# One program for a cross-attention, self-attention and MoE layer: two token streams, heads kept on chip, 32x32 attention tiles

**Profile.** One profiled execution on the slowest core, in us unless ns is written; L12 is line 12 of the kernel. 1 busy time (PEld: TensorE's weight loads), 2 busy tenths in 40 slices (PEclk: granted clock), 3 DMA queues, 4 the chain that ended last, 5 costly groups with the idle time before them and its releaser, 6 DMA issues.

```text
span 920.3 us, 19328 instructions
## 1 busy us (share of the span) xinstructions
PE 843.2 (92%) x7462; PEld 659.7 (72%) x7462; DVE 444.8 (48%) x914; ACT 367.3 (40%) x752; POOL 347.5 (38%) x233
## 2 busy tenths in 40 slices
PE   6989999999999999948988988999889889889998
PEld 4767777777777777736766766788667667677886
DVE  5624444343444434447477385524254773855242
ACT  3213333333333333342564563525215645635340
POOL 3413333344444433016525423444335254234440
PEclk9999999999999999968999988999989999889999
DMA  7203111111111111113321211132423212112311
GB/s 259 69 5 98 48 61 69 52 48 48 48 48 48 48 48 48 59 46 104 112 72 47 93 46 47 68 115 90 166 67 115 69 47 92 46 47 69 115 46 46
DMA packets 28996, 66.14 MB, mean 72 GB/s; under 512 B 3728, under 2 KB 14096, under 8 KB 28816
## 3 DMA queue, kind: packets, MB, share of 16 engines
q1 hardware_dynamic: 28944, 65.42, 21.2%
HBM read 61.15 MB, written 4.26 MB: 71 GB/s over the span
## 4 chain that ended last, share of the span: by engine, by line
PE 35%; DVE 9%; issue 5%; ACT 3%; POOL 2%; POOLq 0%; DVEq 0%; ACTq 0%
PE proj L105 8%; PE proj L106 7%; PE proj L107 7%; PE s L106 2%; PE s L105 2%; PE s L107 2%; PE o L107 2%; PE o L106 2%; PE o L105 2%; ACT k_diag L1093 1%; DVE pr L1310 1%; PE o L1550 1%; PE tr L1480 1%; DVE c_x_hat L1274 1%; PE s L1529 1%
## 5 line engine op out<-in xcount | busy, mean ns | idle before, releaser
L999 POOL TENSOR_TENSOR unit_lo<-raw,unit_hi 128x1024 fp32r<-128x1024 f32 x68 | 166.4, 2463 | 218.9 <-ACT unit_hi L1075 218.9
L105 PE MATMUL proj<-xt_s_hi,unit_hi 128*128 128x512 f32 (+1 forms) x272 | 107.7, 396 | 2.8 <-DVE act_buf L1367 1.5
L106 PE MATMUL proj<-heads_raw,unit_hi 128*128 128x512 f32 (+1 forms) x272 | 104.7, 385 | 0.0
L107 PE MATMUL proj<-xt_s_hi,unit_lo 128*128 128x512 f32 (+1 forms) x272 | 104.6, 385 | 0.0
L1075 ACT ACTIVATE unit_hi<-raw 128x1024 fp32r<-128x1024 f32 x68 | 69.5, 1052 | 62.2 <-PE o L107 46.8
L105 PE MATMUL proj<-ctx_hi,wk_hi 128*128 128x512 f32 x192 | 80.1, 417 | 4.8 <-DVE ctx_lo L602 3.3
L336 POOL TENSOR_SCALAR mask_bias<-mask_raw 128x514 f32<-128x514 uint8 x16 | 10.1, 633 | 193.6 <-DMA mask_raw<-in_mask 193.2
L105 PE MATMUL proj<-wv_hi,ctx_hi 128*128 128x512 f32 x192 | 80.6, 420 | 0.0
L107 PE MATMUL proj<-ctx_hi,wk_lo 128*128 128x512 f32 x192 | 76.9, 400 | 0.0
L107 PE MATMUL proj<-wv_hi,ctx_lo 128*128 128x512 f32 x192 | 76.7, 400 | 0.0
L427 ACT ACTIVATE probs<-probs,exp_bias 128x257 f32<-128x257 f32 x128 | 63.5, 499 | 33.0 <-DVE exp_bias L536 33.0
(11 more groups left out here) (205 smaller groups left out, 1761.8 us busy)
## 6 DMA issues: line engine op xcount, KB each, us to landing
raw<-in_units SPq DMA_DIRECT2D x68, 512.0 KB, 3.5
ctx_raw<-in_ctx_main SPq DMA_DIRECT2D x16, 768.0 KB, 4.3
x_raw<-in_x SPq DMA_DIRECT2D x8, 256.0 KB, 5.1
v_last_now<-vlast_scratch SPq DMA_DIRECT2D x64, 32.0 KB, 1.8
heads_scratch<-heads_t SPq DMA_DIRECT2D x16, 128.0 KB, 1.7
heads_raw<-heads_scratch SPq DMA_DIRECT2D x2, 1024.0 KB, 7.0
res<-in_x SPq DMA_DIRECT2D x8, 256.0 KB, 4.3
out<-y SPq DMA_DIRECT2D x8, 256.0 KB, 3.4
```

The lines of the kernel that those rows point to most:

```text
L105: pe.matmul(out, left[0], right[0], start=first, stop=False)
L106: pe.matmul(out, left[0], right[1], start=False, stop=False)
L107: return pe.matmul(out, left[1], right[0], start=False, stop=last)
L999: pool.tensor_tensor(lo[:, at, :], unit_raw[v], hi[:, at, :].bitcast(F32), ALU.subtract).then_inc(unit_ready, 1)
```

**Starting point.**

- time, median of 3 runs: 919.53 us (917.97 to 920.55)
- the profiled execution, its own time: 922.18 us
- its span: 920.3 us
- mean granted TensorE clock: 0.959
- PE busy: 843.2 us (92%), 7462 instructions
- DVE busy: 444.8 us (48%)
- ACT busy: 367.3 us (40%)
- POOL busy: 347.5 us (38%)
- DMA: 66.14 MB

**Reference program.**

```python
x = x + xattn(layernorm(x), ctx, mask, Wq, Wk, Wv, Wo)      # 257 context keys per batch entry, width 384
x = x + attn(layernorm(x), Wq, Wk, Wv, Wo, bo)              # 32 keys, softmax, denominator + 1e-8
x = x + ffn(layernorm(x), ...)

def ffn(x, n1_w, qkv_w, o_w, n2_w, gate_w, up_w, down_w):
    x = x + causal_attn(rmsnorm(x, n1_w), qkv_w, o_w)
    xn = rmsnorm(x, n2_w)
    gp = softmax(xn @ gate_w.T)                              # 8 experts
    ew = top_k(gp, 2); ew = ew / (sum(ew) + 1e-9)
    return x + (silu(xn @ up_w.T) @ down_w.T) * sum(ew)      # 512 -> 2048 -> 512
```

**Patch.** All runs in one block without a barrier. The heads of the cross attention are split by ACT and POOL into a buffer on chip, pair by pair, and the store to DRAM and the loads are gone. The first projections of the second part stand in PE's order among the work of the last pair. The two halves ("streams") go through output projections and self attentions by turns: while the softmax of one drains, PE's order has the next stream's transposes and values. The nine weight units of that part are loaded and split once for both, in a ring of four; the feed-forward still runs stream by stream with its own loads. Scores and heads of a self attention are 64 matmuls of 32x32 operands each for a group of four heads, into four PSUM banks (`quad`), and the block-diagonal copies are gone. Square sums are derived from the mean and variance. In the cross attention the second set of transposed probabilities uses two of the score banks, and the order in `one_pair` differs a little.

```diff
--- before.py
+++ after.py
@@ -54,16 +54,47 @@
...
-
-
-USE_WO = (0, 16, 32)
-USE_V = (4, 20)
-USE_KQ = (8, 24)
-USE_UP = (36, 44)
-USES = 52 // 2
-AT_USES = (3, 2)
-FREES = 36 // 2
+FFN_UNITS = NU - 9
+LOADS = NU + FFN_UNITS
+RING = 4
...
+PROJ = (tiles("wo", 0, 0) + tiles("wo", 0, 1)[0:2] + tiles("v", 0, 0)[0:2] + tiles("wo", 0, 1)[2:3]
+        + tiles("v", 0, 0)[2:4] + tiles("wo", 0, 1)[3:4]
+        + keys_and_queries(0, 0) + tiles("v", 0, 1) + tiles("wo", 1, 0)
+        + keys_and_queries(0, 1) + tiles("v", 1, 0) + tiles("wo", 1, 1)
+        + keys_and_queries(1, 0) + tiles("v", 1, 1) + tiles("wo", 2, 0)
+        + keys_and_queries(1, 1) + tiles("wo", 2, 1)
+        + [("up", 0, s, j) for s in range(HALVES) for j in range(16)])
...
+QUAD_AT = {use: n for n, use in enumerate(
+    (kind, 4 * g + m) for g in range(len(ATTENTIONS))
+    for kind, m in (("sc", 0), ("sc", 1), ("at", 0), ("sc", 2), ("at", 1), ("sc", 3), ("at", 2), ("at", 3)))}
+QUADS = len(QUAD_AT)
...
+        quad = ps("quad", [P, 4, 512])
+        score_bank = [quad[:, 0, :], quad[:, 1, :], *tr]
+        out_bank = [quad[:, 2, :], quad[:, 3, :]]
...
+        probs_bank = [tr, score_bank[0:2]]
...
+        heads_s = split_pair("heads_s", [P, KC, NB * SEQ])
+        unit_s = [split_pair(f"unit{i}", [P, KC, D]) for i in range(RING)]
+        res = sb("res", [P, TILES, D])
...
-            def store_heads(t, par):
-                q = 2 * t + par
-                sp.wait_ge(heads_ready, q + 1)
-                stand_alone(sp, passed_sp)
-                sp.dma_start(heads_dram[bass.ds(q, 1)].rearrange("o p n -> (o p) n"), heads_t[par][:]
-                             ).then_inc(heads_out[par], 16)
...
+            def low_heads(t, par):
+                q = 2 * t + par
+                pool.wait_ge(heads_hi, q + 1)
+                stand_alone(pool, passed_pool)
+                pool.tensor_tensor(heads_s[1][:, :, bass.ds(64 * q, 64)].rearrange("p g (b i) -> p g b i", b=2),
+                                   heads_t[par][:].rearrange("p (b g i) -> p g b i", b=2, g=KC),
+                                   heads_s[0][:, :, bass.ds(64 * q, 64)].bitcast(F32)
+                                   .rearrange("p g (b i) -> p g b i", b=2), ALU.subtract).then_inc(heads_low, 1)
+
+            def low_unit(u, vs=(0, 1)):
+                hi, lo = unit_s[u % RING]
+                for v in vs:
+                    pool.wait_ge(unit_hi, 2 * u + v + 1)
+                    at = slice(2 * v, 2 * v + 2)
+                    pool.tensor_tensor(lo[:, at, :], unit_raw[v], hi[:, at, :].bitcast(F32), ALU.subtract
+                                       ).then_inc(unit_ready, 1)
+
...
+            def high_heads(t, par):
+                q = 2 * t + par
+                act.wait_ge(heads_ready, q + 1)
+                stand_alone(act, passed_act)
+                act.activation(heads_s[0][:, :, bass.ds(64 * q, 64)].rearrange("p g (b i) -> p g b i", b=2),
+                               heads_t[par][:].rearrange("p (b g i) -> p g b i", b=2, g=KC), ACT.Copy
+                               ).then_inc(heads_hi, 1)
...
+            def add_rows(stage, s, t):
+
+                use, row = ("wo", stage, s, t), HT * s + t
+                to = y[s][:, t, :] if stage == 2 else res[:, row, :]
+                dve.wait_ge(*proj_full(use))
+                if stage == 0 and t == 0:
+                    dve.wait_ge(res_in[s], 16)
+                elif stage == 1:
+                    dve.wait_ge(bo_added, row + 1)
+                chain_r.wait()
+                dve.tensor_tensor(to, proj_out(use)[:], to, ALU.add).then_inc(p_free[PROJ_AT[use] % 2], 1)
+                dve.wait_ge(*proj_free(use))
+                chain_r.step(dve.bn_stats(r_stats[:], to))
+                chain_r.wait()
+                chain_r.step(dve.bn_aggr(r_mean_var[:, row, :], r_stats[:]))
+                chain_r.wait()
+                mean, var = r_mean_var[:, row, 0:1], r_mean_var[:, row, 1:2]
...
+            def softmax(layer, s, m):
+                n = 4 * ATTENTIONS.index((layer, s)) + m
+                grid = quad[:, :, 0:P].rearrange("p a (t j) -> p a t j", t=HT)
+                to = pr[n % 2].rearrange("p (a t j) -> p a t j", a=4, t=HT)
+                flat = pr[n % 2].rearrange("p (n j) -> p n j", j=SEQ)
+                most = r_row_max[:].rearrange("p (a t) -> p a t", a=4)
+                dve.wait_ge(sc_full, n + 1)
+                if layer == 0:
+                    chain_r.step(dve.tensor_reduce(most, grid, AX.X, ALU.max))
+                    chain_r.wait()
+                    dve.tensor_tensor(to, grid, most.unsqueeze(3).to_broadcast([P, 4, HT, SEQ]), ALU.subtract
+                                      ).then_inc(quad_free, 1)
+                else:
+                    dve.tensor_tensor(to, grid, causal[:].unsqueeze(1).unsqueeze(1).to_broadcast([P, 4, HT, SEQ]), ALU.add
+                                      ).then_inc(quad_free, 1)
+                    dve.wait_ge(quad_free, QUAD_AT["sc", n] + 1)
+                    chain_r.step(dve.tensor_reduce(r_row_max[:], flat, AX.X, ALU.max))
+                    chain_r.wait()
+                    dve.tensor_tensor(flat, flat, r_row_max[:].unsqueeze(2).to_broadcast([P, 16, SEQ]), ALU.subtract
+                                      ).then_inc(shifted, 1)
+
+            def softmax_end(layer, s, m):
+                n = 4 * ATTENTIONS.index((layer, s)) + m
+                flat = pr[n % 2].rearrange("p (n j) -> p n j", j=SEQ)
+                dve.wait_ge(exp_ready, n + 1)
+                chain_r.step(dve.tensor_reduce(den[:], flat, AX.X, ALU.add))
+                chain_r.wait()
+                if layer == 0:
+                    chain_r.step(dve.tensor_scalar(den[:], den[:], DEN_EPS, None, ALU.add))
+                    chain_r.wait()
+                chain_r.step(dve.reciprocal(r_den[:], den[:]))
+                chain_r.wait()
+                chain_r.step(dve.tensor_tensor(flat, flat, r_den[:].unsqueeze(2).to_broadcast([P, 16, SEQ]), ALU.mult))
+                chain_r.wait()
+                wait(dve, at_full, n - 1)
+                dve.transpose(pr_t[n % 2], pr[n % 2]).then_inc(pt_ready, 1)
+
+            def low_attend(layer, s, m):
+                n = 4 * ATTENTIONS.index((layer, s)) + m
+                dve.wait_ge(at_hi, n + 1)
+                at = slice(HALF * s, HALF * s + HALF)
+                dve.tensor_tensor(heads_s[1][:, m, at].rearrange("p (t b i) -> p b t i", t=HT, b=4),
+                                  quad[:, :, 0:P].rearrange("p b (t i) -> p b t i", t=HT),
+                                  heads_s[0][:, m, at].bitcast(F32).rearrange("p (t b i) -> p b t i", t=HT, b=4),
+                                  ALU.subtract).then_inc(quad_free, 1)
+
...
+            def drain(layer, s, stage, nxt_s, with_values):
+
+                low_tile(stage, nxt_s, 0)
+                softmax(layer, s, 3)
+                low_tile(stage, nxt_s, 1)
+                normed(stage, nxt_s, 2)
+                softmax_end(layer, s, 3)
+                low_attend(layer, s, 2)
+                if not with_values:
+                    normed(stage, nxt_s, 3)
+                low_tile(stage, nxt_s, 2)
+                if with_values:
+                    normed(stage, nxt_s, 3)
+                    low_attend(layer, s, 3)
+                    low_tile(stage, nxt_s, 3)
+                else:
+                    low_tile(stage, nxt_s, 3)
+                    low_attend(layer, s, 3)
+
...
+            mask_max(last, 1, 0)
+            mask_max(last, 1, 1)
+            add_rows(0, 0, 0)
+            add_rows(0, 0, 1)
+            copy_pt(last, 1, 0)
+            copy_pt(last, 1, 1)
+            add_rows(0, 0, 2)
+            normed(0, 0, 0)
+            normed(0, 0, 1)
+            finish_heads(last, 1)
+            add_rows(0, 0, 3)
+            add_rows(0, 1, 0)
+            low_tile(0, 0, 0)
+            low_tile(0, 0, 1)
+            normed(0, 0, 2)
+            add_rows(0, 1, 1)
+            low_tile(0, 0, 2)
+            normed(0, 0, 3)
+            low_tile(0, 0, 3)
+            add_rows(0, 1, 2)
             dve.wait_ge(gate_step, 3)
-            dve.tensor_tensor(gate_s[1][:, :, 0:NE], shared.gate_raw[:], gate_s[0][:, :, 0:NE].bitcast(F32), ALU.subtract
-                              ).then_inc(gate_step, 1)
+            dve.tensor_tensor(gate_s[1][:, 0:KC * NE], gate_raw[:].rearrange("p c n -> p (c n)"),
+                              gate_s[0][:, 0:KC * NE].bitcast(F32), ALU.subtract).then_inc(gate_step, 1)
+            add_rows(0, 1, 3)
+            dve.wait_ge(const_in, 64)
+
+            normed(0, 1, 0)
+            normed(0, 1, 1)
+            attention(0, 0)
+            drain(0, 0, 0, 1, True)
+            for t in range(HT):
+                add_rows(1, 0, t)
+            normed(1, 0, 0)
+            normed(1, 0, 1)
+            attention(0, 1)
+            drain(0, 1, 1, 0, True)
+            for t in range(HT):
```

(424 more changed lines are left out.)

1215 lines of the change are left out of this document (583 added, 632 removed).

**After the run.** The edit saved 4.8% of the run time.

| | before | after |
|---|---|---|
| time, median | 919.9 us (917.97 to 920.55, 4 runs) | 875.27 us (873.15 to 877.79, 4 runs) |
| ratio | | 0.9517, 95% interval 0.9491 to 0.9544 |
| span of the profiled execution | 920.3 us | 873.1 us |
| mean granted clock | 0.959 | 0.982 |
| DMA | 66.14 MB | 52.80 MB |

The account below looks back on a forecast made before the run. PE was taken to bound the kernel, 843.2 of 920.3 us busy. The sum was 391 + 4 for the last pair + 425 of full-speed work + 8 for the tiles + 34 of losses = 862 us, 80% range 840 to 886.

Parts of the forecast that it names:

- PE bounds the kernel; the large matmuls stay: Whole kernel: PE is the limit, 843.2 of 920.3 us busy, and the change keeps all of the large matmuls.
- The transition's wait goes: Between 391 and 415 us, with 9.8 us of PE work in 24 us: most of the wait is removed.
- 34 us stay, of which 28 us are waits and the end and 6 us lowered clock: Losses left: drains, banks, transition, end and lowered clock, 34 us in place of some 80 and of the transition.
- drains, banks and transition: Waits left: 3 us for each of four drains, 4 us for the four banks, 6 us at the transition.
- The end: End of the kernel, where the last additions and stores trail: 6 us stay.
- the tiles' price: Self attentions' scores and heads: 4,096 instructions of 32x32 at 11 ns cost 45 us, 8 us more, perhaps less.
- the pace of the large matmuls: Behind the transition: a 512-wide matmul costs 0.227 us, the equivalent of 1,656 of them 376 us.
- The half clock: Around the remaining gaps behind the cross attention: 6 us of lowered clock stay.
- The cross attention: Up to about 391 us: solid PE work, left as it is in the sum.
- The way to end slower: 32x32 tiles do not overlap: 4,096 instructions at 40 ns cost 127 us more, about 970 us; chance of slower 0.05.

**Why the prediction was right, and where it missed.**

**The main cause.** The kernel got 44.6 us faster (919.9 to 875.3) because PE, the limit throughout, waits far less at the seams between the parts. Behind the cross attention PE's idle time fell from 62.3 to 28.0 us. The clock was at its 1.2 GHz level for 20.5 us there instead of 72.6; PE was busy in 17.7 us of these instead of 51.7, which is worth some 17 us, an estimate of half the difference. Putting back two orders alone, with heads on chip, shared weights and 32x32 tiles all kept, gave 31.8 of the 44.6 us back: with the drains of three self attentions filled by the same stream's projections the kernel took 895.0 us (+19.8), with nothing behind the cross attention started before the last pair's heads were split 884.3 us (+9.0), with both 907.0 us. Of the 19.8 us with the drains put back, 3.8 us are longer waits for instructions, which come with the small tiles (below). For the other 12.8 us there are only traces: in the kernel before, the first projection starts 11.2 us later than in the one with both orders put back, 8.0 us by the path of the barrier (reading the heads back, zeroing buffers, splitting) and 3.2 us because its cross attention ends later. That part wasn't tried alone.

**Lighter side engines: no gain shown.** ACT is busy 84 us less and POOL 50 us less in this part, but splitting five of the units a second time, 23.9 us more on POOL and 10.5 on ACT, cost 2.7 us, within the spread of the runs. So the splitting that the shared weights save was off the path, or nearly. The block-diagonal copies were not put back. In the kernel before, PE waited 11.7 us for those of the probabilities, and no run tells how much of that went with the copies and how much with the order. Of the 44.6 us, 31.8 come with the order and 11.2 with the earlier first projection, so the net rest is 1.6 us; but the new kernel also carries losses that the old one lacks (smaller tiles, waits for instructions, slower large matmuls), so something of the size of these losses made up for them, and what it was stays open.

**"PE bounds the kernel; the large matmuls stay": right.** PE is busy 95% of the new span.

**"The transition's wait goes": right.** Between 391 and 415 us PE now has 22.1 us of work at the full clock, before 9.8 us at 0.76 and 0.50.

**"34 us stay, of which 28 us are waits and the end and 6 us lowered clock": the idle part right in sum by luck, wrong in what it is made of.** PE's idle time behind 386 us came out at 28.0 us. Waits on other engines are only 15.1 us of it (3.6 for a weight unit, 3.1 for normalized rows, the rest in pieces) where the prediction had 22 us for drains, banks and transition. The end takes 3.2 us instead of 6. 9.1 us are the wait for instructions in the bursts, which it did not have.

**The step that failed: the tiles' price.** A self attention's scores and heads are now many matmuls of 32x32, where there were fewer and wider ones against a block-diagonal copy. The prediction took 11 ns for each of 4,096 matmul records from the cross attention's 32-column matmuls, 45 us in all, 8 us more than before. Their busy time came out at 43.2 us, 5.9 more. But they also bring four times the records, and PE's instructions arrive in blocks of 256: in a dense burst PE overtakes them. That is 9.1 us of waits for no other engine, in eight gaps that all end 1.2 to 1.6 us after an instruction packet has landed. Two half-clock stretches of 6.8 us each go with them: one from 531.9 us on, behind three such gaps of 0.8 to 1.4 us and with one of 2.2 us in it, the other from 596.7 us on, which begins inside a gap of 2.2 us. With the scores issued twice, 2,048 records more, the kernel took 941.4 us (+66), and that wait alone rose from 5.8 to 40.3 us on the scores. The bursts of the cross attention gave a fair price for one burst with large matmuls on either side: one in the changed kernel at 453.9 us runs through its 128 records in 1.2 us without a gap. A self attention's drain has several close together. The kernel before already showed the wait, 1.7 us inside the last heads of the cross attention, which ends 1.3 us after an instruction packet; the prediction put it at nothing. The Trainium skill, "Runtime: NRT & Kernel Launch", section "Instruction fetch mechanics", says that instructions are refilled in 16 KiB blocks of 256. The trace agrees on the block: 16 more packets for 4,096 more instructions. The page calls the cost of crossing a block "mostly hidden"; here it isn't, with gaps of 2.2 us in the changed kernel and up to 3.8 us with doubled scores, and the measurement decides.

**A mis-sized term: the pace of the large matmuls.** The prediction carried 0.227 us over for every 512-wide matmul. The rows that it read it from are key or query projections, not values. These and the up projections, 768 matmuls with the tokens streaming against the weights, came out at 233 ns, the feed-forward's second product at 229 ns. With the buffers of tokens and hidden values moved 64 bytes and the program the same, both ran at 227 ns and the kernel took 869.9 us, 5.4 us less; by the trace the pace is worth 5.5 us.

The median missed by 13.3 us (862 for 875.3). Idle time was met, so the miss is in PE's busy time and the clock: the sum has 828 us of work and 6 us of lowered clock, 834 us, and the trace 845 us (386 and 459.0 behind it). The pace explains some 5.4 us of these 11. The half clock cost some 9 us where 6 were foreseen, half of the 17.7 us in which PE was busy at it. Some 2.5 us of the 11 stay unassigned, and the remaining 2 us of the miss lie between the profiled span and the median. The cross attention, left as it was in the sum, gained a little: 21.33 us for a pair instead of 21.63.

The way to end slower, tiles that don't overlap at 40 ns each, did not happen: 128 records start within 1.1 us. (By its own terms that way ends at 981 us, not at about 970.)

**What to carry over.**

When one engine is the limit, read its waits by kind and ask which independent work could stand in each gap; a second token stream gives such work at every softmax, and putting back two places of the order lost 31.8 of the 44.6 us. Before splitting a matmul into many small ones, count instructions as well as array time: bursts of 128 matmul records with their weight loads, several close together, outran the supply of instructions here. And after any re-layout compare the start-to-start time of the same large matmul; 64 bytes of padding were worth some 5 us.

**What the runs showed of the hardware.**

- Doubling 64 small matmuls for a group of four heads cost 4.1 us a group (66.2 us over 16), though a burst of their 128 records between large matmuls takes 1.2 us. Gaps inside bursts came at multiples of about 128 matmul records, and each ended 1.2 to 1.6 us after an instruction packet of 16 KB had landed (8 gaps in the changed kernel, 24 with the scores doubled). Of PE's other waits of that length in the same two traces, 3 of 23 ended so, so the match is hardly chance.
- 512-wide float32r matmuls at the full granted clock started every 226.7, 229 or 233.3 ns, depending on where their operands lay. Moving the token buffers by 64 bytes took the up projections from 233.3 to 226.7 ns. By the order and sizes of the buffers, tokens and weight units then stand alike to 256 bytes. Placement is not all: with the drains filled as before, one stretch of the second feed-forward product (822 to 845 us) ran at 233.3 ns and the next at 229 ns, in the same buffers. Which relation of the addresses counts was not worked out; one other layout was tried.
